# Second tile's marks, sums and features moved earlier or a step later; ScalarE normalises some gathered blocks

## What was changed

The edge groups' blocks are divided: VectorE normalises T - 2 of the four for groups 0 to 3 and T - 1 for later ones, and ScalarE the others, counted by a semaphore of its own. In the head, the splits of the node weights come ahead of the first group's statistics, and the reads of window starts are put ahead of a store. The first pair's second tile is transposed and summed in the first joint step, behind the group's layer 1. In a joint step, VectorE makes both one-hot matrices together, and takes the second tile's sums' low part in the next step; the window starts of both tiles are read one step ahead. GpSimd's step waits for the low part of the group before, no longer for the second tile's. In a pair step the orders of ScalarE and VectorE change likewise.

```diff
         rel_low_set = sem("rel_low_set")

         pool_passed = sem("pool_passed")
+
+        def dve_blocks(e):
+            return T - 2 if e <= FIRST else T - 1
+
+        def normed_wait(eng, e, k):
+            mine = dve_blocks(e)
+            if k < mine:
+                eng.wait_ge(normed[0], sum(dve_blocks(n) for n in range(e)) + k + 1)
+            else:
+                eng.wait_ge(act_normed, sum(T - dve_blocks(n) for n in range(e)) + k - mine + 1)

         def rows(t, start):
             return t[start:start + G, :].rearrange("(p k) f -> p k f", k=T)
...
                 load_xt(r, 0, True)

             def edge_step(e, last, fast):
+                begins = [begins_of(r, 0) for r in (1, 2)] if last and fast else []
+                if last:
+                    store_rel(e - 1, fast)
                 if e + 2 < EG:
                     load_ea(e + 2)
                 if last and fast:
-                    load_window(1, 0)
-                    load_window(2, 0)
-                store_rel(e, fast)
+                    load_window(1, 0, begins[0])
+                    load_window(2, 0, begins[1])
+                if e != FIRST - 2:
+                    store_rel(e, fast)

             def enter(fast):
                 if not fast:
...
                 for r in (1, 2):
                     if j + 3 < NJ:
                         load_x(r, j + 3)
-                if j + 2 < NJ:
-                    ahead[1, j + 2] = begins_of(1, j + 2)
+                for r in (1, 2):
+                    if j + 2 < NJ:
+                        ahead[r, j + 2] = begins_of(r, j + 2)
                 store_rel(e, True)
                 store(1, j, True)
...
                 b = e % 2
                 for k in ks:
                     if e >= 2:
-                        pool.wait_ge(normed[0], T * (e - 2) + k + 1)
+                        normed_wait(pool, e - 2, k)
                     for s, idx in ((0, src_all), (1, dst_all)):
                         nc.gpsimd.indirect_dma_start(
                             gath[b][:, s, k, :], None, x,
...
                 pass

             def joint_step(e, j):
-                pool.wait_ge(agg_lo_set, tile_no(2, j) + 1)
+                pool.wait_ge(rel_low_set, e)
                 if e + 1 < EG:
                     low_ea(e + 1)
                 set_dst(e)
...
                 if last:
                     turn_nodes(1, 0)
                 layer2(turn)
-                if last and fast:
-                    sum_window(1, 0)
-                if last:
+                if last and not fast:
                     turn_nodes(2, 0)
                 elif e < FIRST:
                     keep_busy(6)
                 if e + 1 < EG:
                     turn_edges(e + 1)
                 if last and fast:
-                    sum_window(2, 0)
+                    sum_window(1, 0)

             def enter(fast):
                 pe.wait_ge(split[1], 1)
...
                 for r, n in ((0, e), (1, j), (2, j)):
                     for c in range(C):
                         layer1(r, n, turn + r, c)
+                    if r == 0 and j == 0:
+                        turn_nodes(2, 0)
+                        sum_window(2, 0)
                 if j + 1 < NJ:
                     turn_nodes(1, j + 1)
                     sum_window(1, j + 1)
...
                 if T - 1 in ks:
                     last.then_inc(normed[r], T)

+            def normalise_edges(e):
+                act.wait_ge(shift_set, e + 1)
+                wait(act, edges_turned, e)
+                for k in range(dve_blocks(e), T):
+                    for s in range(2):
+                        t = 2 * k + s
+                        last = nc.scalar.activation(h[0][:, s * T + k, :], gath[e % 2][:, s, k, :], ACT.Identity,
+                                                    bias=shift[e % 2][:, t:t + 1], scale=rs[e % 2][:, t:t + 1])
+                    last.then_inc(act_normed, 1)
+
             def before_edge(e, fast):
                 return edge_turn(e - 1, fast) if e > 0 else -1
...
                 turn = edge_turn(e, fast)
                 if e + 1 < EG:
                     high_ea(e + 1, fast)
+                if last:
+                    normalise(1, 0, fast)
                 hidden(turn, 0, before_edge(e, fast))
+                if last:
+                    normalise(2, 0, fast, range(0, 2))
                 hidden(turn, 1, before_edge(e, fast))
                 if last:
+                    normalise(2, 0, fast, range(2, T))
                     high_features(1, 0)
                 if e + 1 < EG:
                     deviations(e + 1, e + 1, pair_of(e + 1) if e + 1 <= FIRST else None)
+                if e + 1 < EG:
+                    normalise_edges(e + 1)
+                edge_highs(e, fast)
+                if last and not fast:
+                    high_features(2, 0)
+                if e + 1 < EG:
+                    high_edges(e + 1)
                 if last and fast:
                     high_sums(1, 0, fast)
-                edge_highs(e, fast)
-                if last:
-                    high_features(2, 0)
-                if e + 1 < EG:
-                    high_edges(e + 1)
                 edge_mids(e)
-                if e == FIRST - 2:
-                    normalise(1, 0, True)
-                    normalise(2, 0, True)
-                if last and fast:
-                    high_sums(2, 0, fast)

             def enter(fast):
                 act.wait_ge(loaded[1], LOADS[1])
...
                 if more:
                     normalise(1, j + 1, True)
                 hidden(turn, 0, before_edge(e, True))
-                if more:
+                if j > 0:
                     normalise(2, j + 1, True, range(0, 2))
                 hidden(turn, 1, before_edge(e, True))
+                if j == 0:
+                    high_nodes(2, 0, True)
+                    normalise(2, 1, True, range(0, 2))
                 deviations(e + 1, some(e + 1, EG), pair_of(e + 1))
                 if more:
                     normalise(2, j + 1, True, range(2, T))
                 hidden_turned(1, j, turn + 1, 0)
+                if e + 1 < EG:
+                    normalise_edges(e + 1)
                 hidden_turned(1, j, turn + 1, 1)
                 high_hidden(1, j, turn + 1, 0, before_node(1, j, True))
                 hidden_turned(2, j, turn + 2, 0)
...
                 if e + 1 < EG:
                     high_edges(e + 1)
                 edge_highs(e, True)
+                if more:
+                    high_features(2, j + 1)
                 edge_mids(e)
                 if more:
-                    high_nodes(2, j + 1, True)
+                    high_sums(2, j + 1, True)

             def pair_step(j, fast):
                 turn = node_turn(1, j, fast)
                 more = j + 1 < NJ
                 if more:
                     normalise(1, j + 1, fast)
+                hidden_turned(1, j, turn, 0)
                 if j + 2 < NJ:
                     deviations(stats_turn(j + 2, fast), None, j + 2)
-                hidden_turned(1, j, turn, 0)
+                high_hidden(1, j, turn, 0, before_node(1, j, fast))
                 hidden_turned(1, j, turn, 1)
-                for c in range(C):
-                    high_hidden(1, j, turn, c, before_node(1, j, fast))
+                high_hidden(1, j, turn, 1, before_node(1, j, fast))
                 if more:
-                    normalise(2, j + 1, fast)
+                    normalise(2, j + 1, fast, range(0, 1))
                 hidden_turned(2, j, turn + 1, 0)
+                high_hidden(2, j, turn + 1, 0, before_node(2, j, fast))
+                if more:
+                    normalise(2, j + 1, fast, range(1, 2))
                 hidden_turned(2, j, turn + 1, 1)
-                for c in range(C):
-                    high_hidden(2, j, turn + 1, c, before_node(2, j, fast))
                 if more:
-                    for r in (1, 2):
-                        high_nodes(r, j + 1, fast)
+                    high_nodes(1, j + 1, fast)
+                high_hidden(2, j, turn + 1, 1, before_node(2, j, fast))
+                if more:
+                    normalise(2, j + 1, fast, range(2, T))
+                    high_nodes(2, j + 1, fast)

             run(act, edge_step, enter, joint_step, pair_step)
...
             split_weights(0)
             low_ea(0)
             find_starts()
+            split_weights(1)
+            nc.vector.tensor_copy(w2hi[:, :, :], w2[1][:, :, :]).then_inc(w2hi_set, 1)
+            dve.wait_ge(w2hi_set, 1)
+            nc.vector.tensor_tensor(w2lo[:, :, :], w2[1][:, :, :], w2hi[:, :, :].bitcast(F32), ALU.subtract).then_inc(w2_split, 1)
             prepare(0, 0, None)
             normalise_edges(0, range(T))
             decide()
             low_edges(0)
-            split_weights(1)
-            nc.vector.tensor_copy(w2hi[:, :, :], w2[1][:, :, :]).then_inc(w2hi_set, 1)
-            dve.wait_ge(w2hi_set, 1)
```

(93 more changed lines are left out.)

## The program it belongs to

```python
h = jnp.maximum(_layernorm(x, axis=-1), 0.0)           # x: 50000 x 128
rel_inputs = jnp.concatenate([h[src], h[dst], edge_attr_128], axis=-1)   # 25000 edges
rel_effects = _mlp(rel_inputs, re_w1, re_b1, re_w2, re_b2)             # hidden 256
agg_effects = jax.ops.segment_sum(rel_effects, dst, num_segments=50000)
x = x + _mlp(jnp.concatenate([h, agg_effects], axis=-1), ea_w1, ea_b1, ea_w2, ea_b2)
```

## Baseline

| | before |
|---|---|
| time, median of 3 runs | 942.14 us (941.62 to 942.71) |
| the profiled execution, its own time | 944.39 us |
| its span | 942.2 us |
| busy: TensorE matmul / VectorE / ScalarE / GpSimd | 891.5 / 846.0 / 688.5 / 472.2 us |
| granted clock of TensorE, 100 to 880 us | 1.00 |
| granted clock, 40 to 70 us and 910 to 942 us | 0.89 and 0.82 |
| chain that ended last: PE / DVE / ACT / issue | 52% / 23% / 11% / 9% |

### One profiled run, no edit

One profiled execution on the slowest core, in us unless ns is written; L12 is line 12 of the kernel. 1 busy time (PEld: TensorE's weight loads), 2 busy tenths in 40 slices (PEclk: granted clock), 3 DMA queues, 4 the chain that ended last, 5 costly groups with the idle time before them and its releaser, 6 DMA issues.

```text
span 942.2 us, 19484 instructions
## 1 busy us (share of the span) xinstructions
PE 891.5 (95%) x5446; PEld 745.3 (79%) x5446; DVE 846.0 (90%) x2353; ACT 688.5 (73%) x1376; POOL 472.2 (50%) x502
## 2 busy tenths in 40 slices
PE   4879999999999999999999999999999999999986
PEld 3658888888888888888888888888888888888764
DVE  5978999999999999999999999999999999999744
ACT  1457787777877777778777787787887887777663
POOL 7745455545645545555554554654564555452000
PEclk8989999999999999999999999999999999999987
DMA  7245666665766675675666566666666567566451
GB/s 221 79 125 167 202 208 189 216 202 181 212 197 190 191 223 194 190 219 188 191 209 208 179 212 199 194 197 209 201 196 213 189 190 219 192 184 207 152 148 48
DMA packets 128212, 177.40 MB, mean 188 GB/s; under 512 B 19680, under 2 KB 71648, under 8 KB 128096
## 3 DMA queue, kind: packets, MB, share of 16 engines
q1 hardware_dynamic: 115552, 150.36, 49.5%
q0 software_dynamic: 12544, 25.72, 10.3%
HBM read 130.54 MB, written 45.46 MB: 187 GB/s over the span
## 4 chain that ended last, share of the span: by engine, by line
PE 52%; DVE 23%; ACT 11%; issue 9%; DMA 3%; SPq 1%; POOL 1%; DVEq 0%; ACTq 0%; POOLq 0%
PE l_ps L552 27%; PE l_ps L557 14%; PE agg_ps L517 4%; ACT hid_hi L710 4%; DVE lo L887 4%; DVE rel L898 3%; DVE hid_lo L905 3%; ACT hid L704 3%; DVE hot L930 3%; DVE lo L881 3%; DVE lo L892 3%; PE l_ps L575 3%; ACT hi L677 2%; PE l_ps L579 2%; PE l_ps L576 2%
## 5 line engine op out<-in xcount | busy, mean ns | idle before, releaser
L422 POOL DMA_INDIRECT gath<-in_x,src_all x196 | 209.3, 1068 | 52.5 <-issue 37.9
L422 POOL DMA_INDIRECT gath<-in_x,dst_all x196 | 195.4, 997 | 60.5 <-issue 60.5
L438 POOL TENSOR_TENSOR ea_lo<-ea_in,ea_hi 128x512 fp32r<-128x512 f32 x45 | 58.3, 1296 | 273.7 <-DVE lo L892 273.7
L718 ACT ACTIVATE h<-xin,shift,rs 128x128 f32<-128x128 f32 x392 | 165.5, 486 | 0.0
L704 ACT ACTIVATE hid<-l_ps,b1n 128x512 f32<-128x512 f32 x196 | 133.5, 682 | 42.5 <-PE l_ps L557 42.5
L552 PE MATMUL l_ps<-hi,w1n_hi 128*128 128x512 f32 x392 | 155.8, 398 | 1.3 <-ACT hid L704 1.3
L905 DVE TENSOR_TENSOR hid_lo<-hid,hid_hi 128x512 fp32r<-128x512 f32 x196 | 130.2, 687 | 28.5 <-ACT hid_hi L710 28.5
L552 PE MATMUL l_ps<-hi,w1n_lo 128*128 128x512 f32 x392 | 155.2, 396 | 0.0
L557 PE MATMUL l_ps<-lo,w1n_hi 128*128 128x512 f32 x392 | 123.1, 395 | 0.0
L710 ACT ACTIVATE hid_hi<-hid 128x512 fp32r<-128x512 f32 x196 | 117.6, 627 | 0.0
L874 DVE TENSOR_SCALAR h<-gath,rs,shift 128x128 f32<-128x128 f32 x392 | 105.4, 361 | 2.0 <-DVE shift L865 0.3
(11 more groups left out here) (105 smaller groups left out, 1847.3 us busy)
## 6 DMA issues: line engine op xcount, KB each, us to landing
win<-rel_rows SPq DMA_DIRECT2D x392, 98.0 KB
xin<-in_x_tiles SPq DMA_DIRECT2D x98, 256.0 KB, 5.8
xt<-in_x_turned SPq DMA_DIRECT2D x98, 256.0 KB, 5.4
out<-res SPq DMA_DIRECT2D x98, 256.0 KB, 2.7
rel_rows<-rel_row SPq DMA_DIRECT2D x49, 392.0 KB, 2.4
ea_in<-in_ea_t SPq DMA_DIRECT2D x49, 256.0 KB, 3.4
gath<-in_x,src_all POOLq DMA_INDIRECT x196, 5.5
gath<-in_x,dst_all POOLq DMA_INDIRECT x196, 5.5
```

Of the source, the lines that this page charges most:

```text
L422: nc.gpsimd.indirect_dma_start(gath[b][:, s, k, :], None, x, bass.IndirectOffsetOnAxis(ap=idx[:, e * T + k:e * T + k + 1], axis=0)).then_i ...
L718: last = nc.scalar.activation(h[r][:, k, :], xin[r][j % 3][:, k, :], ACT.Identity, bias=shift[j % 2][:, b:b + 1], scale=rs[j % 2][:, b:b + 1])
```

## Forecast, written ahead of the run

The prediction took TensorE to set the pace in the 46 joint steps and VectorE to be the chain in the head. It summed 942 - 14 (joint steps) - 5 (head) - 2 (tail) = 921 us, range 911 to 937 us.

## Timing with the edit

Run time went up by 3.0%.

The changed kernel takes 970.51 us, median of 4 runs (966.86 to 971.9), against 941.97 us; the ratio is 1.0296, with a 95% interval of 1.0266 to 1.0325. It is 3% slower.

A forecast was written before the change was run, and what follows sets the result against it.

The forecast's parts named there:

- TensorE's wait of 0.46 us a step: Joint steps: TensorE waits for the second tile's one-hot matrix; making it earlier gives back up to 21 us.
- The eight window loads: Joint steps: issue shrinks from 6.28 to about 4.3 us, and the loads land about when VectorE needs them.
- The rival: Joint steps: second window 1 us later makes the loop 18.4 us a step, about 955 us; chance of slower 0.08.
- ScalarE's block between the hidden halves: Joint steps: ScalarE normalises one of four blocks there; second tile's layer 1 waits 0.1 to 0.2 us.
- Head, 5 us: Head: VectorE is the chain; shared normalising, an earlier node-weight split and window-start reads off the queue save 5 us.
- The two terms with a price: Head: half of VectorE's 2.14 us of normalising goes to ScalarE; node-weight split ahead of the gathers' wait, 1.7 us.
- Tail, 2 us: Tail: second matrix (0.61 us) leaves the way from hid_lo to the sums in two of three steps; 2 us saved.
- The joint term: The 46 joint steps: net gain of 0.3 us a step after the new waits, 14 us in all.

## Review

### Why the prediction was wrong

**The outcome and its cause.** The kernel became 28.5 us slower where 21 us faster was forecast. The cause is the place of one VectorE operation in the joint steps: the one-hot matrix of the second tile, made right behind the first tile's. It waits for the second window, the window loads wait for the last stored group, and VectorE's list behind the matrix holds the work that stores the next group. So the steps follow one another only as fast as this round trip through memory: a joint step took 18.91 us, for 17.99 before. With this one operation put back behind the group's results, the changed kernel took 925.3 us and a step 17.93 us. With the early matrix and the early reads of the window starts alone put into the kernel before, that kernel took 981.7 us. The changed kernel with windows that wait for no store took 909.7 us, in a single execution.

**TensorE's wait of 0.46 us a step for the second matrix, worth up to 21 us.** Right: the wait was there to be taken away. With the matrix made directly ahead of the group's results, the step is 17.54 us against 17.93 with the matrix one operation later, and the kernel takes 905.5 us. The sums then start 0.44 us behind the transposes, for 0.88.

**The eight window loads, with their starts read ahead, "land about when VectorE comes to them".** This is the step that failed. The issue of the eight loads shrank as forecast, to 4.06 us. But the sum put nothing down for VectorE's wait, and VectorE stood 2.75 us in front of the second matrix in one step, 109.3 us in front of the matrices in all. The prediction does not write its landing of the last load down; I took it as 2.19 us, from the chain of the kernel before in its head:

```profile
53.88 2.19 DMA win<-rel_rows
```

In the joint steps of the changed kernel it was 4.17 and 2.62 us in two rounds running, and 3.3 us in the mean of the 47 rounds of the chain. The figure was not wrong for the kernel before: by the records of the semaphore that counts these loads, its last load landed 2.4 us after its issue in the mean of the joint steps too. The slower landing came with the change: by the same records 3.4 us in the joint steps, and 3.7 us with the matrix put back behind the results, where VectorE hardly waits for it. So the loop does not make it. Every kernel tried whose eight loads are issued within about 4.2 us, and not within 6.4, has it: 3.2 to 3.7 us in the mean. From the first issue to the last landing, the eight loads took 8.5 us in the mean before and 7.3 us after; the issue gave 2.2 us and the landing took 1.0 back.

The Trainium skill, in "DMA: Bandwidth & Descriptors", section "Latency and other measured facts", says that HBM access latency is 0.2 us on average and 2 us at high load, and that it is the main part of a transfer's fixed cost. The traces agree only in part. In the last rounds of the changed kernel's chain, when GpSimd's gathers had ended (from about 900 us) and the DMA share had gone from 0.61 to 0.50 and below, the last load again took only 2.2 us:

```profile
880.64 2.68 DMA win<-rel_rows
...
899.64 2.26 DMA win<-rel_rows
...
918.57 2.16 DMA win<-rel_rows
...
935.13 2.21 DMA win<-rel_rows
```

But the kernel before had the higher DMA share in its joint steps, 0.63 against 0.60, and the faster landings. And in those last rounds the eight loads were issued nearly as closely as in the joint steps, so their closeness alone does not explain the slow landings either. The slow landings are seen only where a close issue and the busy stretch meet; which other transfers they meet there was not tried.

**The rival: store, landing, window loads, matrix and VectorE's work as a loop, at 18.4 us a step and about 955 us.** The mechanism was the right one, and it even named the condition, a window 1 us later than thought; it came 1.1 us later in the mean. The step was 18.91 us, half a microsecond above that price. The forecast itself did not use the loop: it weighed the landing as a wait that is hidden or not, where it is one term of a round trip that repeats. With the assumed landing and the other parts as one round of the changed kernel shows them, the round is 2.57 + 3.73 + 2.19 + 8.90 = 17.4 us. TensorE's own work needs about 17.5 us a step (17.54 in the best kernel), so the loop had next to no slack, and it passes every late landing on. Even the landing of 2.4 us of the kernel before would have made it 17.6 us. The chance of 0.08 was too low for a case whose own sum stood that near.

**ScalarE's block between the hidden halves, 0.1 to 0.2 us a step.** Not the cause of the loss. Giving the block back to VectorE from group 4 on made the changed kernel 5 us slower (975.4 us). In one step of the changed kernel a weight load in front of layer 1 waits 0.16 us for ScalarE, which is the size forecast; whether such a wait costs time in each step was not measured by itself. The kernel with 17.54 us a step keeps the block on ScalarE.

**Head, 5 us, from half of the normalising on ScalarE and the node weights split earlier.** Right in size: 64.2 to 58.7 us, 5.5 us. The weights are split at 16.6 to 18.4 us, ahead of the statistics, and VectorE normalises with 4 operations in 1.13 us where 8 took 2.14. The two terms with a price, 1.07 and 1.7 us, make 2.8; the rest was put down without one, for the reads of window starts, and no run takes it apart.

**Tail, 2 us, from the second matrix out of TensorE's way in two pair steps.** Right in sign, a fifth of the size: 10.9 us. I counted the operation itself, 0.61 us, twice. TensorE's wait for it was four times as long, for VectorE came to the matrix late (waits from 892 us on before, from 929 us on after: us in total, times, longest):

```profile
PE agg_ps L517 <- DVE hot L930: 5.0, 2, 2.5
```

```profile
PE agg_ps L536 <- DVE hot L974: 0.5, 1, 0.5
```

And the last rows of the kernel before were slow for another reason: TensorE's granted clock had fallen to 0.77 from 905 to 924 us and 0.78 behind that, and the same twelve sums took 1.44 us that take 0.80 in the tail of the changed kernel (chains; first before, then after):

```profile
905.79 1.44 PE agg_ps L517 x12
907.23 0.53 PE l_ps L575
907.76 0.43 PE l_ps L576
```

```profile
939.99 0.80 PE agg_ps L536 x12
940.79 0.29 PE l_ps L594
941.08 0.24 PE l_ps L595
```

The same matmul took 0.43 us at the lower level of 1.2 GHz and 0.24 us at 2.4 GHz. The order with fewer and shorter waits kept the higher level. That the waits made the clock fall is read from these rows and was not tried by itself. It agrees with the Trainium skill, "TensorE: Matmul & The Clock Gate", on its clock gate: the throttled level is the default, and activity releases it. The changed kernel with the matrix put back had a tail of 39.7 us; with the old orders of the pair steps too it had 46.4 us, and TensorE's two waits of 2.5 us again. That is 6.7 us of the 10.8 to the 50.5 us before. The rest is open, and that run kept a clock of 0.96, so not all of the clock's fall lies in those orders.

**The sum.** Forecast for joint steps, head and tail -14 -5 -2 = -21 us; in the spans it was +42.2 -5.5 -10.9 = +25.8 us. The joint term alone turned the answer.

### What to carry to other kernels

Before an operation that waits for a transfer is moved up in an in-order engine's list, ask what in that list feeds the transfer of the next round. If anything does, close the loop and add it up: store, landing, issue of all loads, landing of the last, and every operation from the wait to the next store. Compare the sum with the step and want a margin for landings that come later than in the kernel before: here they spread over 2 us, and their mean rose by 1 us with the change itself.

Of the three places tried in the changed kernel, the best was the last one that still came ahead of the operation's reader, not the earliest that its data might allow: directly ahead of the group's results gave 905.5 us, eight instructions earlier 970.5 us, one later 925.3 us. And an engine's wait is cheap or dear by what hangs on it: 44.7 us of waits for windows left the kernel at 909.7 us once no store stood in their round.

### What the runs showed of the hardware

The landing of the last of eight like loads of 98 KB spread from 2.10 to 4.17 us over the rounds of one execution. Its mean in the joint steps was 2.4 us where the eight were issued over 6.28 us, and 3.4 us where they were issued over 4.06 us. In a tail of 40 to 50 us, TensorE's granted clock was 0.83 in the mean before and 0.98 after, for the same work; its waits for the matrix there were 5.0 and 0.5 us. These rows hold the clock (columns: stretch, length, busy time of PE, PEld, DVE, ACT and POOL with instructions, granted clock, DMA share, GB/s; first before, then after):

```profile
891.70:942.20 50.50, 36.98 (x173) 28.14 (x172) 23.82 (x47) 24.73 (x50) 0.00 (x0) 0.83 0.33 104
```

```profile
928.50:968.10 39.60, 29.88 (x168) 23.04 (x166) 23.52 (x46) 25.30 (x49) 0.00 (x0) 0.98 0.43 133
```
